# Four query projections as three products of rounded high and low parts, with the FFN weight loaded later

**Trace summary.** One profiled execution on the slowest core, in us unless ns is written; L12 is line 12 of the kernel. 1 busy time (PEld: TensorE's weight loads), 2 busy tenths in 40 slices (PEclk: granted clock), 3 DMA queues, 4 the chain that ended last, 5 costly groups with the idle time before them and its releaser, 6 DMA issues.

```text
span 247.9 us, 3782 instructions
## 1 busy us (share of the span) xinstructions
PE 204.7 (83%) x1292; PEld 123.1 (50%) x1304; DVE 170.7 (69%) x358; ACT 136.1 (55%) x238; POOL 118.6 (48%) x93
## 2 busy tenths in 40 slices
PE   0599999987677889899897999199898989998760
PEld 0484834444444544344443341014677769897650
DVE  1782517678688877677869543215898998888875
ACT  2241513303045967868766558335376496788681
POOL 8100414544085957969318371865364354422132
PEclk9999999999999999999999799859999999999995
DMA  6996078985997008873940404220331001101113
GB/s 163 374 367 263 3 254 162 285 260 173 215 307 161 6 5 288 159 159 67 197 99 5 90 7 85 40 54 9 89 89 42 3 0 42 44 3 42 42 44 127
DMA packets 34066, 29.88 MB, mean 121 GB/s; under 512 B 3968, under 2 KB 29568, under 8 KB 34048
## 3 DMA queue, kind: packets, MB, share of 16 engines
q1 hardware_dynamic: 34048, 29.65, 45.0%
HBM read 17.19 MB, written 10.09 MB: 110 GB/s over the span
## 4 chain that ended last, share of the span: by engine, by line
PE 29%; DVE 22%; DMA 14%; SPq 12%; ACT 10%; issue 9%; POOL 4%; DVEq 0%; POOLq 0%; ACTq 0%
DMA region_b<-q_scr 5%; ACT L553 4%; DVE stats L749 4%; DVE nmax L924 4%; PE ps L1106 3%; PE ps L1006 3%; PE ps L1091 3%; PE ps L1154 3%; DMA q_scr<-region_c 3%; PE ps L982 3%; PE ps L996 3%; SPq L313 3%; PE ps L1065 3%; SPq L329 2%; SPq L371 2%
## 5 line engine op out<-in xcount | busy, mean ns | idle before, releaser
L924 DVE TENSOR_REDUCE nmax<-ps 128x4 f32<-128x1024 f32 x32 | 39.1, 1223 | 10.9 <-PE ps L1065 10.7
L516 POOL TENSOR_SCALAR_AFFINE_SELECT region_a<-region_a 128x1024 f32<-128x1024 f32 x32 | 35.2, 1109 | 21.4 <-ACT region_a L695 21.1
L695 ACT ACTIVATE region_a<-ps 128x1024 f32<-128x1024 f32 x32 | 32.7, 1022 | 0.5 <-PE ps L1091 0.5
L692 ACT ACTIVATE region_a<-ps 128x512 f32<-128x512 f32 x32 | 19.2, 600 | 25.0 <-PE ps L1091 24.7
L1106 PE MATMUL ps<-region_a,v_aug 128*32 128x512 f32 x192 | 28.1, 660 | 4.6 <-POOL region_a L516 4.6
L996 PE MATMUL ps<-region_a,region_c 128*128 128x512 f32 x64 | 29.0, 598 | 0.0
L1091 PE MATMUL ps<-region_b,kst 98*128 98x512 bf16 x96 | 27.7, 392 | 1.4 <-ACT region_a L695 0.5
L921 DVE TENSOR_REDUCE nmax<-ps 128x4 f32<-128x512 f32 x32 | 21.8, 682 | 9.1 <-PE ps L1049 8.8
L553 ACT ACT_TABLE_LOAD x17 | 21.8, 1283 | 1.1 <-PEq L1250 0.8
L559 ACT ACTIVATE std<-mv,eps_sb 128x1 f32<-128x1 f32 x32 | 9.4, 294 | 23.6 <-DVE mv L750 23.5
L1065 PE MATMUL ps<-kst,region_b 96*128 96x128 bf16 x256 | 20.0, 222 | 1.4 <-DVE nmax L924 0.8
(11 more groups left out here) (102 smaller groups left out, 428.1 us busy)
## 6 DMA issues: line engine op xcount, KB each, us to landing
region_b<-q_scr SPq DMA_DIRECT2D x8, 768.0 KB, 6.7
q_scr<-region_c SPq DMA_DIRECT2D x8, 384.0 KB, 3.5
x_sb<-x SPq DMA_DIRECT2D x8, 256.0 KB, 5.9
q_scr<-region_c SPq DMA_DIRECT2D x8, 256.0 KB, 3.3
attn_t<-o_sb SPq DMA_DIRECT2D x32, 64.0 KB, 2.3
rden_bc<-r_scr SPq DMA_DIRECT2D x8, 256.0 KB, 3.4
out<-region_b SPq DMA_DIRECT2D x8, 256.0 KB, 2.0
kst<-k_scr SPq DMA_DIRECT2D x8, 192.0 KB, 3.1
```

What stands on the lines that cost most here:

```text
L516: pool.affine_select(out=blocks, in_=blocks, compare_op=ALU.is_ge, fill=0.0, base=0, pattern=[[0, 2], [0, REP], [1, P]], channel_multiplie ...
L692: nc.scalar.activation(probs[:, u % PRING, 0, :], ps[:, 3, :], ACT.Exp, scale=float(HEAD_DIM) ** -0.5).then_inc(exp_done, 1)
L695: nc.scalar.activation(probs[:, u % PRING, 1:3, :], ps[:, 4:6, :], ACT.Exp, scale=float(HEAD_DIM) ** -0.5).then_inc(exp_done, 1)
L924: nc.vector.tensor_reduce(nmax[:, gi % 2, 1, heads], ps[:, 1:3, :].rearrange("p a (r k) -> p r a k", r=REP), AX.XY, ALU.max, negate=True). ...
```

**Old kernel.**

- median of 3 runs: 249.63 us (247.29 to 251.06)
- profiled execution: 249.63 us, span 247.9 us
- TensorE matmul busy: 204.7 us, 83%
- VectorE busy: 170.7 us, 69%
- ScalarE busy: 136.1 us, 55%
- GpSimd busy: 118.6 us, 48%
- mean granted TensorE clock: 0.967
- chain of waits, by engine: PE 29%, DVE 22%, DMA 14%, SyncE issue 12%, ACT 10%

**Computes.**

```python
n = layernorm(x)                                   # 1024 x 512
q, k, v = n @ wq, n @ wk, n @ wv                   # 512, 128, 128 columns
q, k = rope(q), rope(k)
a = softmax(causal(q @ k.T / 4)) @ v               # per head
x = x + layernorm(a @ wo)
n = layernorm(x)
w = one_hot(top2(softmax(n @ W_gate.T))) weighted  # 8 experts
y = n @ W_base.T + b_base + (((n @ A.T) * w) @ B)
x = x + layernorm(y)
```

**Change tried.** Each query set takes 24 matmuls of type float32r in place of 8 of float32: high weight by high input, low weight by high input, high weight by low input. ScalarE writes the rounded high parts (a second copy of each transposed tile, and one copy of each half of wq). The low parts are differences: GpSimd makes those of tiles 0 to 3 and of both halves of wq, VectorE those of tiles 4 to 7. In the first five steps of the attention loop three matmuls each stand where one stood. The new buffers lie over others, the high part of wq over that of the wide FFN weight, so that this weight is loaded in step 9 of SyncE's loop, after the last projection, and no more at the start.

```diff
--- before.py
+++ after.py
@@ -66,7 +66,9 @@
 
 ROPE_3 = {0: 1, 1: 2}
 
-MATMULS_4 = (1, 1, 1, 1, 1)
+MATMULS_Q = 3 * 2 * KC
+MATMULS_4 = (3, 3, 3, 3, 3)
+WCAT_STEP = 9
 ROTATE_4, SPLIT_HIGH_4, SPLIT_MIDDLE_4, WRITE_4 = 5, 10, 12, 14
 
 SPLIT_WEIGHTS = {15 + j: j for j in range(8)}
@@ -104,11 +106,13 @@
         wo_h = over("wo_h", [P, REP, DIM], "region_c", 0)
         attn_h = over("attn_h", [P, 2, REP * SEQ], "region_c", 2048)
         wcat_h = over("wcat_h", [P, KC, CAT], "region_c", 4096)
+        wq_l = over("wq_l", [P, KC, DIM], "region_c", 0)
         wo_sb = sb("wo_sb", [P, REP, DIM])
         wcat_sb = sb("wcat_sb", [P, KC, CAT])
 
         wo_l = over("wo_l", [P, REP, DIM], "wo_sb", 0)
         wcat_l = over("wcat_l", [P, KC, CAT], "wcat_sb", 0)
+        wq_h = over("wq_h", [P, KC, DIM], "wcat_sb", 0)
         lora_b_sb = sb("lora_b_sb", [P, DIM])
         bias_sb = sb("bias_sb", [P, DIM])
         ident_sb = sb("ident_sb", [P, P])
@@ -122,6 +126,7 @@
         o_sb = sb("o_sb", [P, 2, REP, SEQ])
         attn_t = sb("attn_t", [P, BATCH, REP * SEQ])
         attn_l = over("attn_l", [P, BATCH, REP * SEQ], "attn_t", 0)
+        xn_h = over("xn_h", [P, KC, TOKENS], "attn_t", 0)
 
 
         late_set = region_c[:, 2048:3072].rearrange("p (i n) -> p i n", i=2)
@@ -155,6 +160,7 @@
         region_b = sb("region_b", [P, RING * 2048])
         qst = region_b[:, :].bitcast(BF16).rearrange("p (s h n) -> p s h n", s=RING, h=GROUP_HEADS)
         xn_sb = region_b[:, 4096:8192].rearrange("p (t n) -> p t n", t=TILES)
+        xn_l = [over("xn_l0", [P, KC, HALF], "region_b", 8192), over("xn_l1", [P, KC, HALF], "o_sb", 0)]
         z1 = region_b[:, 0:1024].rearrange("p (a n) -> p a n", a=2)
         xn1_sb = region_b[:, 1024:2048].rearrange("p (a n) -> p a n", a=2)
         hw = region_b[:, 2048:2304].rearrange("p (a n) -> p a n", a=2)
@@ -190,6 +196,10 @@
         xn_ready = sem("xn_ready")
         xnt_psum = sem("xnt_psum")
         xnt_ready = sem("xnt_ready")
+        xn_high = sem("xn_high")
+        xn_low = [sem("xn_low0"), sem("xn_low1")]
+        wq_high = sem("wq_high")
+        wq_low = sem("wq_low")
         proj_psum = sem("proj_psum")
         v_psum = sem("v_psum")
         v_ready = sem("v_ready")
@@ -276,6 +286,13 @@
             copy(o_sb[:, gi % 2, :, qt * P:(qt + 1) * P], ps[:, 6 + qt, :].rearrange("p (r n) -> p r n", r=REP))\
                 .then_inc(o_ready[gi >= VECTOR_OUT], 1)
 
+        def low_of_x(engine, t):
+            engine.wait_ge(xn_high, t + 1)
+            engine.wait_ge(xnt_ready, t + 1)
+            cols = slice(t * P, (t + 1) * P)
+            engine.tensor_tensor(xn_l[t // 4][:, :, (t % 4) * P:(t % 4 + 1) * P], xn_t[:, :, cols],
+                                 xn_h[:, :, cols].bitcast(F32), ALU.subtract).then_inc(xn_low[t // 4], 1)
+
         block = ctx.enter_context(nc.Block())
 
 
@@ -294,7 +311,6 @@
             sp.dma_start(wq_sb[:, :, 256:512], wq_v[:, :, 256:512]).then_inc(wq_loaded[1], 16)
             sp.dma_start(mask_f[:, :], maskq).then_inc(mask_loaded, 16)
             sp.dma_start(wo_sb[:, :, :], wo.rearrange("(r p) n -> p r n", p=P)).then_inc(late_loaded, 16)
-            sp.dma_start(wcat_sb[:, :, :], wcat.rearrange("(c p) n -> p c n", p=P)).then_inc(late_loaded, 16)
             sp.dma_start(lora_b_sb[:, :], lora_b).then_inc(late_loaded, 16)
             sp.dma_start(bias_sb[:, :], bias.partition_broadcast(P)).then_inc(late_loaded, 16)
             sp.dma_start(iota_sb[:, :], iota).then_inc(late_loaded, 16)
@@ -410,6 +426,10 @@
                     gi, r = divmod(n - lag, 4)
                     if r == 0 and 0 <= gi < count:
                         what(gi)
+                if n == WCAT_STEP:
+
+                    sp.wait_ge(proj_psum, len(SETS))
+                    sp.dma_start(wcat_sb[:, :, :], wcat.rearrange("(c p) n -> p c n", p=P)).then_inc(late_loaded, 16)
                 if n == WRITE_4:
                     write_q(4)
                 if n in LOADS:
@@ -434,9 +454,22 @@
             pool.wait_ge(pool_const, 3)
             pool.memset(kst[SROWS:TROWS, :, :, :], 1.0).then_inc(pool_const, 1)
             pool.wait_ge(pool_const, 4)
+            def low_of_wq(g):
+
+                cols = slice(g * 256, (g + 1) * 256)
+                pool.wait_ge(wq_high, g + 1)
+                pool.tensor_tensor(wq_l[:, :, cols], wq_sb[:, :, cols], wq_h[:, :, cols].bitcast(F32), ALU.subtract)\
+                    .then_inc(wq_low, 1)
+
+            for t in range(3):
+                low_of_x(pool, t)
+            low_of_wq(0)
+            low_of_x(pool, 3)
             for i in range(len(SETS) - 1):
                 a = i % 2
 
+                if i == 1:
+                    low_of_wq(1)
                 pool.wait_ge(rope_mul, i + 1)
                 if i >= 2:
                     pool.wait_ge(part_l[1], i - 1)
@@ -563,6 +596,13 @@
                 act.wait_ge(xnt_psum, t + 1)
                 nc.scalar.copy(xn_t[:, :, t * P:(t + 1) * P], ps[:, t % 2, :].rearrange("p (c n) -> p c n", c=KC))\
                     .then_inc(xnt_ready, 1)
+                nc.scalar.copy(xn_h[:, :, t * P:(t + 1) * P], ps[:, t % 2, :].rearrange("p (c n) -> p c n", c=KC))\
+                    .then_inc(xn_high, 1)
+
+            def high_of_wq(g):
+                act.wait_ge(wq_loaded[g], 16)
+                nc.scalar.copy(wq_h[:, :, g * 256:(g + 1) * 256], wq_sb[:, :, g * 256:(g + 1) * 256])\
+                    .then_inc(wq_high, 1)
 
             def split_high(i):
 
@@ -605,6 +645,7 @@
                 sqrt(0, t)
                 copy_xnt(t - 1)
             sqrt(0, 4)
+            high_of_wq(0)
             copy_xnt(3)
             for t in range(5, TILES):
                 sqrt(0, t)
@@ -614,6 +655,7 @@
             split_high(0)
             split_middle(0)
             copy_v(1)
+            high_of_wq(1)
             for i in range(1, 4):
                 split_high(i)
                 split_middle(i)
@@ -817,6 +859,9 @@
             for i in range(3):
                 for step in range(3):
                     rope(i, step)
+                if i == 0:
+                    for t in range(4, TILES):
+                        low_of_x(dve, t)
             rope(3, 0)
 
             def invert(gi):
@@ -962,13 +1007,13 @@
             def turn_x(t):
                 pe.wait_ge(xn_ready, t + 1)
                 if t >= 2:
-                    pe.wait_ge(xnt_ready, t - 1)
+                    pe.wait_ge(xn_high, t - 1)
                 for c in range(KC):
                     last = nc.tensor.transpose(ps[:, t % 2, c * P:(c + 1) * P], xn_sb[:, t, c * P:(c + 1) * P],
                                                ident_sb[:, :])
                 last.then_inc(xnt_psum, 1)
 
-            def project(i, first=0, count=2 * KC):
+            def project(i, first=0, count=MATMULS_Q):
 
                 if i >= 3:
 
@@ -985,18 +1030,27 @@
                                                         start=(c == 0), stop=(c == KC - 1))
                 else:
                     half, g = SETS[i]
-                    pe.wait_ge(wq_loaded[g], 16)
+                    pe.wait_ge(wq_high, g + 1)
                     if i == 2:
 
                         pe.wait_ge(v_ready, 2)
-                    pe.wait_ge(xnt_ready, 4 * half + 4)
+                    pe.wait_ge(xn_high, 4 * half + 4)
                     for m in range(first, first + count):
-                        ri, c = divmod(m, KC)
+                        if m < 4 * KC:
+                            ri, term, c = m // (2 * KC), m // KC % 2, m % KC
+                        else:
+                            ri, term, c = (m - 4 * KC) // KC, 2, m % KC
+                        if m == KC:
+                            pe.wait_ge(wq_low, g + 1)
+                        if m == 4 * KC:
+                            pe.wait_ge(xn_low[half], 4)
+                        w, xn = ((wq_h, xn_h[:, c, half * HALF:(half + 1) * HALF]),
+                                 (wq_l, xn_h[:, c, half * HALF:(half + 1) * HALF]),
+                                 (wq_h, xn_l[half][:, c, :]))[term]
                         col = (2 * g + ri) * P
-                        last = nc.tensor.matmul(ps[:, SET_BANKS[i][ri], :], wq_sb[:, c, col:col + P],
-                                                xn_t[:, c, half * HALF:(half + 1) * HALF],
-                                                start=(c == 0), stop=(c == KC - 1))
-                if first + count == 2 * KC:
+                        last = nc.tensor.matmul(ps[:, SET_BANKS[i][ri], :], w[:, c, col:col + P], xn,
+                                                start=(term == 0 and c == 0), stop=(term == 2 and c == KC - 1))
+                if SETS[i] == "K" or first + count == MATMULS_Q:
                     last.then_inc(proj_psum, 1)
 
             def project_v(t):
@@ -1022,7 +1076,7 @@
             for i in range(1, 4):
                 project(i)
 
-            project(4, 0, 2 * KC - sum(MATMULS_4))
```

(3 more changed lines are left out.)

**Effect.** Slower: a run takes 1.0% more time than it did.

| | before | changed |
|---|---|---|
| median of 21 runs | 249.84 us (246.29 to 251.51) | 251.01 us (248.99 to 253.68) |
| ratio, changed to before | | 1.0100, interval 1.0062 to 1.0137 |
| profiled execution | 249.63 us, span 247.9 us | 250.43 us, span 248.7 us |
| TensorE matmul busy | 204.7 us | 201.0 us |
| VectorE busy | 170.7 us | 178.6 us |

The changed kernel is slower by 0.6 to 1.4%. The ratio leaves disturbed runs out, more of them among those of before, so it is larger than the quotient of the two medians, 1.005.

The account below looks back on a forecast made before the run. Up to 66 us one chain bounds: set 0, keys, their rotation and scratch writes, set 2's writes and query load. Keys' end about zero (-0.9 + 1.0), late load 0.3 us cost, loop start 0.7 us gain: 249.2 us, 246.0 to 252.5.

Parts of the forecast that it names:

- the sum: For the keys' end: 0.9 us gained on set 0 against 1.0 us of later start, about zero.
- What they save has slack: Sets 2 to 4 on TensorE run beside the transfers; their saving of 2 to 3 us before the first scores has slack.
- 0.7 us of gain for less work: In the attention loop's start, less work on TensorE was taken to gain 0.7 us.
- the load of set 2's queries at 65.7 us: End of the chain up to 66 us; the first scores were said to wait for this load.
- Set 0 was sized right: First projection on TensorE: 24 matmuls in 6.0 us instead of 6.87 us, starting about 1.0 us later, near 17.8.
- forecast 18.6: GpSimd's low part of half of wq, 2.4 us long, ready at about 18.6 us, just ahead of its use.
- forecast about zero: Shift of the keys' end on TensorE: -0.9 us and +1.0 us, about zero.
- VectorE's four low parts fall into its idle time: VectorE's four low parts were to fit its idle time before the keys' end; no cost was counted.
- The late load: The 1.3 MB load in step 9, ahead of a small row-maxima transfer: up to 1 us possible, 0.3 us allowed.

**Why the prediction was right and wrong.**

The forecast was 249.2 us, 0.4 us below the kernel before, within 2%; measured were 251.01 us, in the range given but on the other side, 0.6 to 1.4% above before.

**The main cause.** The changed kernel loses because its shorter projections leave TensorE idle for 4.6 us ahead of the first scores (0.9 us before); its granted clock (1.00 is full speed) halves there, from about 52 to 58 us. With 16 matmuls that nothing reads in that gap and no other change, the kernel took 247.69 us and, in a second set of runs, 247.83 us; with the gap open it took 251.01 and 250.22 us. That is 2.4 to 3.3 us between medians from different chips. Against the kernel before, the ratio was 1.0100 and 1.0078 with the gap open and 0.9936 and 1.0033 with it filled: most of the loss or all of it. With the gap filled the change is worth about nothing, close to what the sum said. That the gap costs is shown by this. That the low clock is the way in which it costs was argued: no run changed the clock and left the gap as it was, and of two profiled executions with the gap open one had half as much time at low clock as the other (3.4 and 6.8 us) and was only 0.3 us faster.

**"What they save has slack" failed.** The prediction took the 2 to 3 us that sets 2 to 4 save on TensorE as harmless slack, and even allowed 0.7 us of gain for less work. It also had the first scores wait for the load of set 2's queries at 65.7 us; in the trace of the kernel before, they waited for the keys and began at 54.0 us, and only the fifth step needed that load. So the saving opened a gap ahead of 54 us. TensorE did save about 3 us (its last matmul before the scores ended at 49.9 us, not 53). But idle time isn't neutral for this engine: the granted clock went from 1.00 to 0.50, that is from 2.4 to 1.2 GHz, during 4.6 us without a matmul, and was back only at about 58.6 us, with matmuls running from 54.5 us. The Trainium skill has this rule ("TensorE: Matmul & The Clock Gate", section "What's actually happening": an idle array falls to 1.2 GHz and activity releases it to 2.4 GHz). By that rule, filling the gap keeps the clock, and the traces agree: 1.00 from 50 to 60 us in both profiled executions with the gap filled. In the prediction it should have been a rival with a price.

**What low clock costs where it matters.** With all of set 4 moved ahead of the scores, TensorE was busy for only 2.5 of 6 us before 60 us, the clock fell at 62 us and stayed down to about 82, and the kernel took 254.0 us. There, 14.6 us of score steps became 18.7 us, and a group of eight score matmuls on the chain of waits took 0.87 us instead of 0.45 us.

**Set 0 was sized right.** The forecast had it start near 17.8 us and end where it ended before, by 6.0 us for 24 matmuls against 6.87 us and 1.0 us of lateness. It ran from 17.2 to 23.4 us, with about 0.3 us of waiting for the low weight (ready at 18.4, forecast 18.6), against an end of 23.6 us before. One float32r matmul of 512 columns took 0.23 us. The keys were done at 36.4 us instead of 36.7. The earlier times are luck: the first load of x, with which both chains of waits begin, landed 0.55 us earlier in that execution. Counted from there, set 0 began 0.95 us late (forecast 1.0) and the keys were 0.3 us late (forecast about zero).

**"VectorE's four low parts fall into its idle time" failed.** They took 5.61 us instead of the under 3 us that four subtractions of 0.68 us make, and ended at about 37.0 us, 0.6 us behind the keys. One of them took 2.84 us; GpSimd made the low part of half of wq from 33.29 to 35.88 us, beside them (the four on VectorE with shortest, median and longest in ns, then GpSimd's):

```profile
L293 DVE TENSOR_TENSOR xn_l<-region_a,xn_h x4: 677/1163/2841, 31.4 to 36.3; 128x512 fp32r<-128x512 f32 x4
```

```profile
33.29 2.59 POOL L461 TENSOR_TENSOR wq_l<-region_c,wq_h 128x1024 fp32r<-128x1024 f32 x1 [0.17 <-ACT wq_h L604]
```

The Trainium skill ("GPSIMD Engine Reference", section "Specifications") says that GpSimd shares its SBUF interfaces with VectorE and contends with VectorE instructions that have two SBUF inputs, which these have; the trace agrees, with 0.68 us for the shortest and 2.84 us for the longest. Without these four the kernel took 249.75 us, 0.5 to 1.3 us less than with them, which isn't clear of noise. With the gap filled too, it took 248.5 us, no less than with the gap filled alone (247.7 to 247.8), so the two don't simply add.

**The late load** was allowed 0.3 us. Moved alone in the kernel before, it gave a median of 247.91 us against 250.1 us and a ratio of 1.0062 (1.0004 to 1.012); no wait for it is seen in the trace. Its price stays open between nothing and 1.2%.

**What stays open.** In the traces the gap and the low clock don't delay the row maxima of the first four steps: those of step 3 end at about 65.9 us with the filler as without it, and step 4 waits for the load of set 2's queries in both (it lands at 66.8 us in the changed kernel and at 66.2 and 66.5 us with the filler). By 91 us the filled kernel is 0.3 to 0.7 us ahead. At 130 us it isn't ahead at all: the same reduction of row maxima starts at 130.1 and 130.2 us with the gap open, at 130.2 and 130.6 us with it filled, and at 129.9 us in the kernel before. By the product on GpSimd near 156 us it is 0.8 to 2.1 us ahead (157.3 and 156.9 against 156.1 and 155.2 us; 155.8 us before). Much of what the traces show of the loss thus arises after 130 us, in two steps of the chain. A small copy on VectorE took 1.59 and 2.17 us with the gap open, against 0.89 us twice; in each of the four traces it ended within 0.05 us of the end of a product on GpSimd, which had begun 0.3 to 1.1 us later with the gap open. And one issue of a transfer by SyncE took 2.02 and 1.33 us, where the same issues took 0.6 us. In the trace of the changed kernel:

```profile
131.44 1.59 DVE nmax_p L979
...
138.92 2.02 SPq L389
```

How these hang on the gap at 50 us isn't shown, and one profiled execution of each kernel may not be the typical one. The kernel before with a gap cut into it was slower by 0.4% only, which isn't clear of noise, and its profiled execution reaches GpSimd's product at 155.7 us, as without the gap. Nor is it explained why float32 products with all the new copies and low parts, which leave no such gap, took 253.16 us (5 runs). That filling the gap gives time back is shown; the way down to the last instruction isn't.

**What to carry to other kernels.**

Before counting a faster TensorE phase as slack, look at what the engine does behind it: here a gap of 4.6 us ahead of dependent matmuls came with half the clock, and cost more than the phase saved. Where such a gap can't be closed, unused matmuls into a free PSUM bank (the memory that TensorE writes to) are worth a try, 16 of them here; moving real work there is only good if the place it came from isn't left so sparse that the clock falls there. And a two-input subtraction on VectorE is to be priced beside what GpSimd does at that moment.

**What the runs showed of the hardware beyond that.**

- Half a clock shows in each matmul: three float32r matmuls of 512 columns of the changed kernel took 1.63 us at 0.50 and 0.94 us at 1.00 (start, us, engine, line):

```profile
56.21 1.63 PE L1051 MATMUL ps<-xn_h,wq_h 128*128 128x512 f32 x3
...
59.22 0.94 PE L1051 MATMUL ps<-xn_h,wq_l 128*128 128x512 f32 x3
```

- The clock can also fall where no gap is as long as that one: with set 4 ahead of the scores it went down at about 62 us, behind gaps of at most 2.2 us, and stayed at 0.50 through the 16 us from 64 to 80 us, with 2.6 to 3.5 us busy in each 4.
- Runs of one kernel spread, and the mean clock with them: the kernel before alone ran from 245.01 to 252.09 us on one chip, with mean clocks of 0.967 to 0.972 in its seven fastest runs and 0.950 to 0.968 in its ten slowest.
